# Reordering the first items of two cross attentions, and moving two small jobs between engines

### Which function is being tuned?

```
def _layernorm(x, axis=-1, eps=1e-05):
    m = jnp.mean(x, axis=axis, keepdims=True)
    v = jnp.var(x, axis=axis, keepdims=True)
    return (x - m) / jnp.sqrt(v + eps)

# attention of layer L (16 heads of 64; x: 32 x 128 x 128, context: 32 x 77 x 96)
    q = split_heads(x @ Wq)
    k = split_heads(context @ Wk)
    v = split_heads(context @ Wv)
    sim = jnp.einsum('bhid,bhjd->bhij', q, k) * SCALE
    attn = jax.nn.softmax(sim, axis=-1)
    out = jnp.einsum('bhij,bhjd->bhid', attn, v)
    out = out.transpose(0, 2, 1, 3).reshape(b, sq, HEADS * DIM_HEAD)
    return out @ Wo + bo
...
    x = x + _L0_xattn_ref(_layernorm(x, axis=-1), ctx_768, ...)
    x = x + _L0_ffn_ref(_layernorm(x, axis=-1), ...)
    x = x + _L1_xattn_ref(_layernorm(x, axis=-1), ctx_768, ...)
    x = x + _L1_ffn_ref(_layernorm(x, axis=-1), ...)
    return x
```

### Which lines change?

In the first attention, slot 1: VectorE takes the sums of item 0 and the low parts of key pairs 6 and 7 before the maxima and the subtraction of item 1. ScalarE casts key pair 5 after the exponential of item 0, and the second half of Wv between key pairs 6 and 7. Key pairs 6 and 7 swap their banks (4 and 0 for 0 and 4), so pair 6 no longer waits for item 0's subtraction, and item 0's transposes wait for 7 low parts, not 8. Four matmuls whose result nobody reads (`keep_clock(4, 3)`) and a wait go. ScalarE and no longer VectorE copies the products of items 0 and 1. GpSimd makes the second half of Wv's low part and the first bias addition after item 0's normalisation, and normalises batches 2 and 3 of the layer norm in both attentions, a job that VectorE had. In the second attention, ScalarE puts the exponential of item 1 between its two copies of item 0's transposed weights.

```diff
--- before.py
+++ after.py
@@ -36,7 +36,7 @@
 NCH = INNER // P
 HALF = NCH // 2
 HI8 = H // 2
-KEYS_AT = (2, 0, 4, 2, 4, 6, 0, 4)
+KEYS_AT = (2, 0, 4, 2, 4, 6, 4, 0)
 WQ_BANK = ((0, 7), (0, 1))
 WK_BANK = ((2, 6), (2, 3))
 TOK_BANK = ((0, 7), (6, 7))
@@ -95,7 +95,7 @@
 
 def attended_on_act(L, j):
 
-    return L == 1 and j != ITEMS - 2
+    return j < 2 if L == 0 else j != ITEMS - 2
 
 
 def second_half(b):
@@ -532,7 +532,7 @@
                     need(pe, S["t_sb"], 2 * j - 1 + odd)
                     if j == 0:
 
-                        pe.wait_ge(K["kp_lo"], (NCH, 2 * NCH)[L])
+                        pe.wait_ge(K["kp_lo"], (NCH - 1, 2 * NCH)[L])
                     if odd:
 
                         need(pe, *bank5_filled(L, j + 1))
@@ -678,15 +678,13 @@
                     keys(0, 5, KEYS_AT[5])
                 if k == 1:
 
+                    pe.wait_ge(K["kp_lo"], 5)
+                    keys(0, 6, KEYS_AT[6])
                     pe.wait_ge(X[0]["sub"], 1)
-                    keys(0, 6, KEYS_AT[6])
-                    pe.wait_ge(K["kp_lo"], 5)
                     keys(0, 7, KEYS_AT[7])
                     pe.wait_ge(K["kp_lo"], 6)
                     for n in range(2):
                         values(0, n, values_bank(0, n))
-                    pe.wait_ge(X[0]["sub"], 2)
-                    keep_clock(4, 3)
                 if k in WT_BEHIND:
                     f0_weights_T(WT_BEHIND[k])
                 if k == 9:
@@ -1124,8 +1122,8 @@
                 act.wait_ge(X[L]["sub"], j + 1)
                 S_.activation(prob[:, j % 3], prob[:, j % 3], ACT.Exp, scale=DH ** -0.5).then_inc(X[L]["exp"], 1)
 
-            def weights_T(L, j):
-                for odd in range(2):
+            def weights_T(L, j, odds=(0, 1)):
+                for odd in odds:
                     act.wait_ge(X[L]["t_psum"], 2 * j + odd + 1)
                     need(act, X[L]["pv_psum"], j - 1)
                     S_.copy(pT[:, j % 2, HALF * odd:HALF * (odd + 1)].rearrange("k m t -> k (m t)"), bank(4 + odd, NK, BANK)).then_inc(X[L]["t_sb"], 1)
@@ -1140,11 +1138,13 @@
                     weights_T(L, k - 2)
                 before_exp(k)
                 if (L, k) == (1, 1):
-                    weights_T(1, 0)
+                    weights_T(1, 0, (0,))
                 if 2 <= k < ITEMS + 2 and attended_on_act(L, k - 2):
                     attended(L, k - 2)
                 if k < ITEMS:
                     exps(L, k)
+                if (L, k) == (1, 1):
+                    weights_T(1, 0, (1,))
                 after_exp(k)
 
             def f0_weights_hi(q):
@@ -1153,11 +1153,11 @@
 
             def x0_before(k):
                 if k == 0:
-                    for p in (4, 5):
-                        keys(0, p, KEYS_AT[p])
+                    keys(0, 4, KEYS_AT[4])
                 if k == 1:
-                    for p in (6, 7):
-                        keys(0, p, KEYS_AT[p])
+                    keys(0, 6, KEYS_AT[6])
+                    split_raw(2, 0, 1, halves(wv_h, 1, CD))
+                    keys(0, 7, KEYS_AT[7])
                 if k == 3:
                     tokens_hi(0, 1)
                 if (k, True) in VALUES[0]:
@@ -1174,7 +1174,7 @@
 
             def x0_after(k):
                 if k == 0:
-                    split_raw(2, 0, 1, halves(wv_h, 1, CD))
+                    keys(0, 5, KEYS_AT[5])
                 if k == 1:
                     for n in range(2):
                         values(0, n, values_bank(0, n))
@@ -1501,9 +1501,6 @@
                 V.tensor_tensor(xb(b), xb(b), bank(WO_BANK[b], P, P), ALU.add).then_inc(X[L]["x_upd"], 1)
 
             def slot(L, k, fill):
-                if (L, k) == (0, 1):
-                    maxima(L, k)
-                    below_maxima(L, k)
                 if 1 <= k <= ITEMS:
                     sums(L, k - 1)
                 if (L, k) == (0, 1):
@@ -1511,7 +1508,7 @@
                         keys_lo(0, p, KEYS_AT[p])
                 if (L, k) == (1, 1):
                     keys_lo(1, 7, KEYS1_BANK[7])
-                if k < ITEMS and (L, k) != (0, 1):
+                if k < ITEMS:
                     maxima(L, k)
                     below_maxima(L, k)
                 fill(k, True)
@@ -1554,8 +1551,6 @@
                 if k == 0:
                     for p in (4, 5):
                         keys_lo(0, p, KEYS_AT[p])
-                if k == 2:
-                    normalise(0, 1)
                 if k in WT_BEHIND:
                     f0_weights_lo(WT_BEHIND[k])
                 if k == 4:
@@ -1789,8 +1784,6 @@
                     if k == 8:
                         f1_tokens_lo(0)
                     return
-                if k == 1:
-                    normalise(2, 1)
                 if k == 2:
                     tokens_lo(1, 1)
                 if k == 6:
@@ -1899,6 +1892,12 @@
                 pool.wait_ge(LN["eps"], NPAIR * st + pr + 1)
                 G.tensor_tensor(rstd[:, bs], var_eps[:, bs], minus_half[:], ALU.pow).then_inc(LN["rstd"], 1)
 
+            def normalise(st, pr):
+
+                pool.wait_ge(LN["rstd"], NPAIR * st + pr + 1)
+                for b in range(PAIR * pr, PAIR * (pr + 1)):
+                    G.tensor_scalar(xn[:, b], xb(b), mv[:, b, 0:1], rstd[:, b:b + 1], ALU.subtract, ALU.mult).then_inc(LN["xn"], 1)
+
             def bias_added(L, pr):
 
                 pool.wait_ge(LN["xn"], NB * 2 * L + PAIR * (pr + 1))
@@ -1931,12 +1930,14 @@
 
             rstds(0, 0)
             low_part(2, 0, 0, wv_h, wv_l, CD, 0)
-            low_part(2, 0, 1, wv_h, wv_l, CD, 0)
-            bias_added(0, 0)
             for k in range(1, ITEMS + 1):
                 normed(0, k - 1)
+                if k == 1:
+                    low_part(2, 0, 1, wv_h, wv_l, CD, 0)
+                    bias_added(0, 0)
                 if k == 2:
                     rstds(0, 1)
+                    normalise(0, 1)
                 if k == 3:
                     bias_added(0, 1)
 
@@ -1972,6 +1973,8 @@
                 if k == 7:
                     rstds(3, 0)
                 normed(1, k - 1)
+                if k == 1:
+                    normalise(2, 1)
                 if k == 7:
                     pool.wait_ge(LN["xn"], 3 * NB + PAIR)
                 w_lo(k - 1)
```

### What does the profiler show before the change?

One profiled execution on the slowest core, in us unless ns is written; L12 is line 12 of the kernel. 1 busy time (PEld: TensorE's weight loads), 2 busy tenths in 40 slices (PEclk: granted clock), 3 DMA queues, 4 the chain that ended last, 5 costly groups with the idle time before them and its releaser, 6 DMA issues.

```text
span 203.4 us, 3871 instructions; the slowest of 8 cores (201.7 to 203.4 us)
## 1 busy us (share of the span) xinstructions
PE 191.6 (94%) x1376; PEld 157.3 (77%) x1376; DVE 155.2 (76%) x329; ACT 130.3 (64%) x252; POOL 72.8 (36%) x93
## 2 busy tenths in 40 slices
PE   7788989999999998999998999999999999999994
PEld 2477867789989895666875889888998979887773
DVE  0277978787784899886789786774587888999984
ACT  2266947565570679683667886566399789866630
POOL 0012545255240103643406968585200006432220
PEclk9999999999999999999999999999999999999999
DMA  5999741000033000000042203303403008100001
GB/s 85 244 255 210 187 141 49 2 0 5 0 103 106 0 3 0 0 0 2 16 92 83 91 24 94 101 7 103 106 0 104 5 4 231 79 0 2 0 0 52
DMA packets 16565, 13.15 MB, mean 65 GB/s; under 512 B 3625, under 2 KB 14451, under 8 KB 16419
## 3 DMA queue, kind: packets, MB, share of 16 engines
q1 hardware_dynamic: 16547, 12.91, 24.4%
HBM read 12.63 MB, written 0.28 MB: 63 GB/s over the span
## 4 chain that ended last, share of the span: by engine, by line
PE 68%; DVE 15%; ACT 7%; DMA 3%; issue 3%; POOL 2%; SPq 1%; DVEq 0%
PE banks L80 13%; PE banks L81 11%; PE banks L82 11%; PE banks L590 7%; PE banks L560 7%; PE banks L540 6%; DMA ctx_raw<-in_ctx 3%; DVE kp_l L1536 2%; PE banks L484 2%; DVE x_prob L1483 2%; PE banks L651 1%; DVE x_mx L1476 1%; ACT x_pT L1131 1%; DVE f_w_l L1702 1%; PE banks L471 1%
## 5 line engine op out<-in xcount | busy, mean ns | idle before, releaser
L1921 POOL TENSOR_TENSOR x_prob<-x_prob,x_ri 128x308 f32<-128x308 f32 x32 | 21.7, 699 | 26.4 <-DVE x_ri L1491 26.3
L1342 ACT ACTIVATE f_h<-banks,f_cols 128x256 f32<-128x256 f32 (+1 forms) x48 | 24.5, 547 | 6.7 <-PE banks L82 5.9
L1781 DVE TENSOR_TENSOR f_hl<-f_h,f_hh 128x512 fp32r<-128x512 f32 x32 | 22.8, 722 | 3.1 <-ACT f_hh L1349 1.7
L2003 POOL TENSOR_TENSOR f_acc<-f_acc,f_part 128x256 f32<-128x256 f32 (+1 forms) x10 | 11.4, 1141 | 35.2 <-ACT f_acc L1395 19.4
L1131 ACT COPY x_pT<-banks 77x512 f32<-77x512 f32 x32 | 17.1, 582 | 8.0 <-PE banks L540 7.8
L80 PE MATMUL banks<-f_hh,f_w_h 128*128 128x256 f32 (+1 forms) x58 | 20.7, 356 | 1.1 <-POOL f_hl L1952 0.5
L80 PE MATMUL banks<-xh,f_w_h 128*128 128x256 f32 (+1 forms) x58 | 20.4, 352 | 0.6 <-ACT f_h L1208 0.4
L81 PE MATMUL banks<-xl,f_w_h 128*128 128x256 f32 (+1 forms) x58 | 19.3, 334 | 0.0
L81 PE MATMUL banks<-f_hl,f_w_h 128*128 128x256 f32 (+1 forms) x58 | 19.3, 332 | 0.0
L82 PE MATMUL banks<-f_hh,f_w_l 128*128 128x256 f32 (+1 forms) x58 | 19.2, 331 | 0.0
L82 PE MATMUL banks<-xh,f_w_l 128*128 128x256 f32 (+1 forms) x58 | 19.2, 331 | 0.0
(11 more groups left out here) (234 smaller groups left out, 491.7 us busy)
## 6 DMA issues: line engine op xcount, KB each, us to landing
raw<-in_L_ffn_W SPq DMA_DIRECT2D x8, 512.0 KB, 4.4
wo<-in_L_xattn_Wo SPq DMA_DIRECT2D x2, 512.0 KB, 7.8
f_gb<-gates_by_expert SPq DMA_DIRECT2D x2, 512.0 KB, 5.6
f_gb<-gates_by_expert SPq DMA_DIRECT2D x1, 1024.0 KB, 8.7
raw<-in_L_xattn_Wv SPq DMA_DIRECT2D x2, 384.0 KB, 6.4
raw<-in_L_xattn_Wq SPq DMA_DIRECT2D x2, 256.0 KB, 5.9
f_h<-in_L_ffn_up_w SPq DMA_DIRECT2D x1, 512.0 KB, 8.5
f_h<-in_L_ffn_down_w SPq DMA_DIRECT2D x1, 512.0 KB, 5.8
```

The costliest lines, as they stand in the source:

```text
L1342: last = S_.activation(h1[:, s % RING1, hs], bank(s % 2, P, hs.stop - hs.start, hs.start), ACT.Relu, bias=cols[:, c:c + 1])
L1781: V.tensor_tensor(hl1[:, b], h1[:, b], hh1[:, b].bitcast(F32), ALU.subtract).then_inc(M["h_lo"], 1)
L1921: G.tensor_tensor(prob[:, j % 3, hs], prob[:, j % 3, hs], ri[:, j % 2, hs].unsqueeze(2).broadcast_to([P, HALF, NK]), ALU.mult).then_inc(X[ ...
```

### How fast was the old version?

| what | before |
|---|---|
| device time, median of 3 runs | 205.7 us (205.66 to 205.72) |
| the profiled execution | 205.14 us, span 203.4 us on its slowest core |
| spans of the 8 cores | 201.7 to 203.4 us, granted TensorE clock 0.997 to 1.0 |
| TensorE busy | 191.6 us, 94% of the span |
| VectorE / ScalarE / GpSimd busy | 155.2 / 130.3 / 72.8 us |
| maxima, sums of an item (VectorE) | 784 and 783 ns each |
| normalisation of half an item (GpSimd) | 699 ns |
| TensorE busy from 22 to 26, 26 to 30, 30 to 34, 34 to 38, 38 to 42 us | 3.88, 3.42, 3.70, 3.99, 4.00 of 4.00 us |
| TensorE busy from 112 to 116, 116 to 120 us | 3.75, 4.00 of 4.00 us |
| GpSimd busy from 112 to 116 us | 3.97 of 4.00 us |

### What was predicted before the run?

TensorE was taken to bound the kernel from about 34 us on, so delays in filling the first attention's pipeline pass to the end. Sum: 205.7 + 1.8 (first attention) - 0.5 (second) = 207.0 us, range 205.4 to 208.8.

### Faster or slower?

Slower: a run takes 1.7% more time than it did.

The changed kernel takes 208.78 us (median of 4 runs, 208.54 to 209.58) where the kernel before took 205.71 us beside it: a ratio of 1.0167 with a 95% interval of 1.0138 to 1.0195, so 3.1 us slower. The profiled execution took 208.74 us, with a span of 207.0 us on its slowest core, core 5 in both profiles.

A forecast was written before the change was run, and what follows sets the result against it.

The forecast's parts named there:

- a late exponential of item 1: First attention, ScalarE: exponential at 27.2 us, three us later, delaying the copies; 1.5 to 2.0 us of delay when TensorE is full.
- 0.5 us gained in the second attention: Second attention: exponential of item 1 ahead of one of two copies gains 0.55 us against TensorE's 0.73 us wait; gain 0.5.
- The main cause: First attention: item 1's subtraction lies behind more of VectorE's work, so its exponential on ScalarE comes three us later.
- The forecast start of the exponential: First attention, ScalarE: exponential of item 1 at 27.2 us, three us later than its start at 24.18.
- the product's: First attention, TensorE: product of item 0 starts at about 30.7 us, where it started at 29.23 before.
- The step that failed: the clock: TensorE: a longer gap could lower its clock, which would lie above the sum; no size given.
- the four idle matmuls removed save nothing on the path: First attention, TensorE: removing four matmuls whose result nobody reads saves nothing on the path.
- The other delays in the first attention: First attention: late exponential, values, weights' copies and ScalarE's two extra copies (0.6 each) give 1.5 to 2.0 us of delay.
- The mechanism: Second attention: exponential of item 1 ahead of one copy, and GpSimd can normalise between two items; gain 0.5 us.

### Why was the prediction wrong in size and right in direction?

**What was forecast.** 207.0 us with a range of 205.4 to 208.8: slower, by a late exponential of item 1 in the first attention that delays ScalarE's copies (1.5 to 2.0 us), less 0.5 us gained in the second attention. Measured were 208.78 us, at the upper end of the range: 3.1 us slower, where the sum had 1.3. Below, the first attention is measured on core 5, the slowest core, from the start of item 0's subtraction on VectorE to the start of item 3's product on TensorE, behind which TensorE is full: 22.72 us before, 27.03 us after, a loss of 4.31 us.

**The main cause, and it was foreseen.** The new order of VectorE in slot 1 of the first attention costs the time: of the 4.31 us lost, 3.43 go when the old order alone is put back, about 2.2 of them through TensorE's clock. Item 0's sums and two low parts now stand ahead of item 1's subtraction; ScalarE works its list in order, so its exponential of item 1 moved from 24.18 to 27.31 us, and the copy of item 0's weights behind it from 27.25 to 28.87, while TensorE stood still for 2.69 us. With the old order of maxima and sums put back alone, and all else of the change kept, the ratio to the kernel before was 1.0004 (interval 0.9983 to 1.0025), 205.8 us where that kernel takes 205.7. With only the new order put into the kernel before, together with the exchanged banks and without the four idle matmuls, it was 1.0154 (interval 1.0108 to 1.0200), 208.9 us. Both directions agree. The forecast start of the exponential (27.2) was met at 27.31. So was the product's (30.7, or 1.5 us later than before): with the gap filled by idle matmuls, so that the clock stays, item 0's product comes 10.43 us behind item 0's subtraction, where it was 8.95 before.

**The step that failed: the clock.** The prediction named a longer gap that lowers TensorE's clock only as something above its sum, and gave it no term. It happened. Within the 2.69 us without work the granted clock of core 5 fell to 0.50, 1.2 GHz, and stayed there until 36 us although TensorE worked all the time from 30 us on. With ten idle matmuls in the gap the clock stayed at 1.00 and 2.17 us of the 4.31 us lost in the first attention came back; the kernel took 206.5 us (ratio 1.0037, interval 1.0007 to 1.0067). That is what the sum of 207.0 us without this term should be compared with. How much the clock costs differs from core to core, 0.6 to 1.1 us on six cores of the profiled run and 2.2 us on two; the slowest core of each timed run was one of those with the longer stretch at half clock (mean 0.983 or 0.984). The Trainium skill, page "TensorE: Matmul & The Clock Gate", section "HAM oscillation — how this bites in real kernels", describes waits that throttle the engine, so that the work behind them starts cold. Core 5 agrees, with a clock of 0.50 on the first matmuls behind its wait of 2.69 us; on the other seven cores the work behind the same wait started at full clock, and the clock fell about 1 to 2.5 us later. That the four idle matmuls removed save nothing on the path was forecast, and nothing here speaks against it. Their removal was not what lowered the clock: in the changed kernel TensorE is busy where they had stood (4.00 of 4.00 us from 22 to 26 us), the gap opened at 27.3 us, and with the old order put back and these matmuls still left out the clock was 0.997 or more on all cores.

**The other delays in the first attention.** Forecast were 1.5 to 2.0 us in all without the clock. With the gap filled 24.86 - 22.72 = 2.14 us are left, a little more than that. Of it 1.26 us goes with the old order (24.86 - 23.60, the distance with the old order put back). The new order put alone into the kernel before gives the same price on the one core that kept its full clock, 1.25 us. The other 0.88 us stays with the rest of the change, ScalarE's casts and copies and GpSimd's work, and was not divided further. Putting the two copies back on VectorE alone brought 0.17 us, while TensorE ran at half clock and was the slower side; what they cost at full clock wasn't measured. GpSimd takes 1.58 us for the two normalisations that VectorE did in 0.60, and TensorE waited 0.87 us for them once the old order was put back. The prediction had no such term. The Trainium skill, page "GPSIMD Engine Reference", section "Elementwise — side-by-side cycle accounting", has a two-input addition at 1.96 times VectorE's time on GpSimd; this case's traces show 2.6 times for the one-input normalisation in the first attention (1.58 and 0.60 us) and 1.7 times in the second (1.57 and 0.90 us).

**The second attention.** Forecast were 0.5 us gained. From item 1's first scores to its product the trace of the changed kernel shows 0.41 us less than before (8.66 and 8.25 us), and with this part alone in the kernel before it is 0.42 us. There the timed ratio was 0.9936 (0.9913 to 0.9960), a larger gain than the trace explains. The mechanism was right: ScalarE's exponential of item 1 goes ahead of one copy, TensorE's wait for item 1's weights shrinks from 0.73 to 0.37 us, and GpSimd has room for the 1.57 us of normalisation between two items.

**The balance.** Core 5's items began 0.14 us later, it lost 4.31 us in the first attention, gained 0.41 in the second and about 0.4 more behind it, whose cause wasn't looked for: 3.6 us of span on core 5, 3.1 us in the medians.

### What carries over to other kernels?

Moving an operation ahead in one engine's queue delays everything behind it, and the price appears where another in-order engine holds unrelated copies behind the operation that was passed over: follow the passed-over item through the next queue before the favoured one. Where such a shift opens a gap of TensorE, put the clock into the sum as a term of its own, with a range: a wait of 2.69 us lowered it on all eight cores and doubled the loss on the slowest, one of 1.78 us lowered it on seven of eight, and with waits of at most 1.37 us, the old order put back, no core fell below a mean of 0.997. Idle matmuls that are to hold the clock belong where the gap is: ten of them in the new gap brought back 2.17 us, and the four of the kernel before had stood in front of item 0's transposes, where the gap no longer is.

### What did the hardware show unexpectedly?

The same wait lowers the clock on one core and not on another, and not at the same moment. With VectorE's new order alone put into the kernel before, TensorE waited 1.78 us for the same copy on core 0 and on core 5; on core 0 the clock then fell to half, on core 5 it stayed at full speed, and core 5, whose items had started 1.6 us later, finished its span 0.9 us earlier (205.9 and 206.8 us). In the changed kernel all eight cores waited 2.7 us and all eight clocks fell. On core 5 the fall came within the wait. On core 0 TensorE was at work again from 30.23 us, and the clock fell only after 32 us, as the windows of core 0 show (busy us of each engine; the third number from the right is the granted clock):

```profile
31.00:32.00 1.00, 1.00 (x17) 0.85 (x16) 0.46 (x4) 0.58 (x1) 0.35 (x2) 1.00 1.00 231
32.00:33.00 1.00, 1.00 (x7) 0.61 (x4) 0.00 (x0) 0.00 (x0) 0.90 (x2) 0.75 0.86 258
...
35.00:36.00 1.00, 1.00 (x6) 1.00 (x5) 0.86 (x2) 1.00 (x3) 0.00 (x0) 0.54 0.00 0
```

It was back at full speed from 36 us on, while core 5, which had begun its half clock about 3 us earlier, got it back no sooner. So the length of the wait alone doesn't tell whether the clock falls, when it does, or for how long: TensorE was busy for the whole of each microsecond from 31 to 36 us on both cores.

The slowest core sets the time: in the run with the order alone the four cores with a mean clock of 0.983 or 0.984 had spans of 206.5 to 206.9 us, the four with 0.990 to 1.0 had 205.2 to 205.9. Transposes slow down with the clock like matmuls: eight took 1.91 us at half speed and 1.04 us at full.
